# One region of rows per expert in a routed feed-forward kernel: slots from running bases, one tile list per layer, tiles moved in place at register addresses

## The edit

The two buffers in DRAM become one, `rowbuf`, with a region of 16 tiles for each expert and one more. A row's slot is now its rank plus a base per expert, to which each batch's counts are added. After the last batch of a layer, `slot_list` builds one list of tiles and their experts, in which partition n works out tile n; two products with the identity turn it into a row. SyncE reads tile numbers from the list into registers, eight at a time, and loads and stores each tile alone, the result over its input. The buffer is cleared in 17 transfers of 1 MB, 9 ahead of layer 1 and 8 ahead of layer 3. Gating of layer 3 takes the three largest logits directly, and their softmax weights are worked out for all batches inside the expert loop. The copies of the first weights run two tiles ahead, in four buffers in both layers. The constants of layer 6 are prepared with those of layer 4, ahead of layer 3's expert loop, and batches 1 to 3 are normalised in layer 4's periods 1, 5, 8 instead of 0, 4, 8. The diff is cut; most of its removed lines are left out, since they stand in the kernel above.

```diff
 SLOT_TILES = {l: -(-(T * TOPK[l] + MOE[l][0] - 1) // BODY) * BODY for l in MOE}
-RING = {l: 8 // MOE[l][1] for l in MOE}
-LIMIT = {l: [min(SLOT_TILES[l], (512 * TOPK[l] * (b + 1) + MOE[l][0] * (P - 1)) // P) for b in range(B)] for l in MOE}
+RING = 4
+LATE = (1, 5, 8)
+REGION = T
 GRID = 16
 TAB = 4 * GRID + 1 + D
 COMP = 32
...
+        w1s = {1: [e_sb[:, 0:512], e_sb[:, 512:1024], eT[:, 0:512], eT[:, 512:1024]], 3: [tile_of_(e_sb, i, 256) for i in range(4)]}
...
+        NR = 17 * REGION
+        rowbuf = nc.dram_tensor("rowbuf", (NR * P, D), F32, kind="Internal").ap()
...
+            sp.wait_ge(s_set, 8)
+            NZ = 16 * P
+            def clear(l, i):
+                load(s_zero[l], rowbuf[i * NZ:(i + 1) * NZ].rearrange("(p a r) f -> p a (r f)", p=P, r=GT),
+                     zero[:, :].unsqueeze(1).to_broadcast([P, NZ // (P * GT), GT * P]))
+            for i in range(9):
+                clear(1, i)
+            def tiles_of(i):
+                _, values = nc.values_load_multi_w_load_instructions(at_list[0:1, bass.ds(i * BODY, BODY)], engines=(mybir.EngineType.SP,), min_val=0, max_val=NR - 1,
+                                                                     skip_runtime_bounds_check_because="minimums on the chip bound them")
+                return values
+            def tile_load(at, u):
+                sp.dma_start(tile_of(xs, u), rowbuf[bass.ds(at * P, P)]).then_inc(s_xs[u // GT], 16)
+            def tile_store(at, u):
+                sp.dma_start(rowbuf[bass.ds(at * P, P)], tile_of(ys, u)).then_inc(s_ys[u // GT], 16)
...
+                if l == 1:
+                    for i in range(9, 17):
+                        clear(3, i)
+                sp.wait_ge(s_es, 1 if l == 1 else 2)
+                now = tiles_of(0)
                 sp.wait_ge(s_sc_x, gather_before[l] + 16 * T * TOPK[l])
-                for r in range(2):
-                    group_load(l, r, r)
+                for u in range(BODY):
+                    tile_load(now[u], u)
                 for i in range(1, SLOT_TILES[l] // BODY):
-                    for r in range(2):
-                        sp.wait_ge(s_xt, i * BODY + (tb - BODY + GT * (r + 1)))
-                        group_load(l, i * 2 + r, r)
-                        sp.wait_ge(s_yb, i * BODY + (tb - BODY + GT * (r + 1)))
-                        group_store(l, i * 2 + (r - 2), r)
-                for r in range(2):
-                    sp.wait_ge(s_yb, tb + SLOT_TILES[l] - BODY + GT * (r + 1))
-                    group_store(l, SLOT_TILES[l] // GT - 2 + r, r)
+                    after = tiles_of(i)
+                    for u in range(BODY):
+                        sp.wait_ge(s_xt, tb + (i - 1) * BODY + u + 1)
+                        tile_load(after[u], u)
+                        sp.wait_ge(s_yb, tb + (i - 1) * BODY + u + 1)
+                        tile_store(now[u], u)
+                    now = after
+                for u in range(BODY):
+                    sp.wait_ge(s_yb, tb + SLOT_TILES[l] - BODY + u + 1)
+                    tile_store(now[u], u)
...
+                if b == 0 and part == 0:
+                    pool.wait_ge(s_zero[l], loads[s_zero[l].name])
...
+                        nc.gpsimd.indirect_dma_start(rowbuf[0:MOE[l][0] * REGION * P], bass.IndirectOffsetOnAxis(slots[:, k * T + t:k * T + t + 1], 0), tile_of(xn_all, t), None).then_inc(s_sc_x, 16)
...
+                if b == 0 and part == 0:
...
+                        pool.wait_ge(s_ys[r], 16 * GT * (tile_before[l] + SLOT_TILES[l]) // BODY)
...
+                        nc.gpsimd.indirect_dma_start(tile_of(yg[l][b], w * K + k), None, rowbuf[0:MOE[l][0] * REGION * P], bass.IndirectOffsetOnAxis(slots[:, c:c + 1], 0)).then_inc(s_gat[b], 16)
...
                 for w in range(W):
+                    t = b * W + w
+                    v.max(tile_of(top, t, 8), tile_of(lg3, t, E))
                 dve.drain()
                 for w in range(W):
+                    t = b * W + w
+                    v.max_index(tile_of(top_i, w, 8), tile_of(top, t, 8), tile_of(lg3, t, E))
                 dve.drain()
                 v.tensor_copy(top_f[:, :], top_i[:, :])
+                dve.drain()
+                ranked = top_f[:, :].rearrange("p (w k) -> p k w", w=W)[:, 0:3]
+                chosen = choice[:, :].rearrange("p (k w e) -> p k w e", k=3, w=W)
                 for k in range(3):
+                    v.tensor_tensor(chosen[:, k], iota[:, :].unsqueeze(1).to_broadcast(w_), ranked[:, k].unsqueeze(2).to_broadcast(w_), ALU.is_equal)
+                dve.drain()
+                v.tensor_reduce(gsel[:, 0:W * E], choice[:, :].rearrange("p (k n) -> p n k", k=3), AX_X, ALU.add).then_inc(s_sel, 1)
             def route(l, b):
                 E = MOE[l][0]
+                K, n = TOPK[l], W * E
+                if b == 0:
+                    v.tensor_copy(base[:, 0:E], base0[:, 0:E])
+                    dve.drain()
                 dve.wait_ge(s_rank, (b + 1) if l == 1 else B + b + 1)
+                placed = rank_bank(l, b)
+                v.tensor_tensor(slot_at[:, 0:n].rearrange("p (w e) -> p w e", w=W), placed[:, 0:n].rearrange("p (w e) -> p w e", w=W),
+                                base[:, 0:E].unsqueeze(1).to_broadcast([P, W, E]), ALU.add)
+                dve.drain()
+                v.tensor_tensor(slot_k[:, 0:K * n].rearrange("p (k n) -> p k n", k=K), choice[:, 0:K * n].rearrange("p (k n) -> p k n", k=K),
+                                slot_at[:, 0:n].unsqueeze(1).to_broadcast([P, K, n]), ALU.mult)
+                v.tensor_tensor(base[:, 0:E], base[:, 0:E], placed[:, n:n + E], ALU.add).then_inc(s_rk, 1)
                 dve.drain()
                 v.tensor_reduce(slot_f[:, 0:K * W], slot_k[:, 0:K * n].rearrange("p (t e) -> p t e", e=E), AX_X, ALU.add)
                 dve.drain()
                 v.tensor_copy(slots[:, :].rearrange("p (k t) -> p k t", k=3)[:, 0:K, b * W:(b + 1) * W],
                               slot_f[:, 0:K * W].rearrange("p (k w) -> p k w", k=K)).then_inc(s_slot, 1)
+            def slot_list(l):
+                E, NS = MOE[l][0], SLOT_TILES[l]
+                many = cmp_[0:NS, 0:E * 16].rearrange("p (e m) -> p e m", e=E)
+                summed = cmp_[0:NS, 0:E * E].rearrange("p (e f) -> p e f", e=E)
+                v.tensor_tensor(count[0:NS, 0:E], base[0:NS, 0:E], base0[0:NS, 0:E], ALU.subtract)
+                dve.drain()
+                v.tensor_tensor(many, count[0:NS, 0:E].unsqueeze(2).to_broadcast([NS, E, 16]), full[0:NS, :].unsqueeze(1).to_broadcast([NS, E, 16]), ALU.is_gt)
+                dve.drain()
+                v.tensor_reduce(ntile[0:NS, 0:E], many, AX_X, ALU.add)
+                dve.drain()
+                v.tensor_tensor(summed, ntile[0:NS, 0:E].unsqueeze(1).to_broadcast([NS, E, E]),
+                                upto[:, :].rearrange("p (e f) -> p e f", e=16)[0:NS, 0:E, 0:E], ALU.mult)
+                dve.drain()
+                v.tensor_reduce(ends[0:NS, 0:E], summed, AX_X, ALU.add)
+                dve.drain()
+                v.tensor_scalar(reach[0:NS, 0:E], ends[0:NS, 0:E], number[0:NS, 0:1], None, ALU.is_le)
+                dve.drain()
+                v.tensor_tensor(reach[0:NS, E:2 * E], reach[0:NS, 0:E], ntile[0:NS, 0:E], ALU.mult)
+                dve.drain()
+                v.tensor_reduce(at_f[0:NS, 0:2], reach[0:NS, 0:2 * E].rearrange("p (i e) -> p i e", i=2), AX_X, ALU.add)
+                dve.drain()
+                v.tensor_scalar(of_f[0:NS, 0:1], at_f[0:NS, 0:1], float(E - 1), None, ALU.min)
+                v.tensor_scalar(at_f[0:NS, 1:2], at_f[0:NS, 1:2], -1.0, number[0:NS, 0:1], ALU.mult, ALU.add)
+                dve.drain()
+                v.scalar_tensor_tensor(of_f[0:NS, 1:2], at_f[0:NS, 0:1], float(REGION), at_f[0:NS, 1:2], ALU.mult, ALU.add).then_inc(s_tl, 1)
+                dve.wait_ge(s_tlP, 1 if l == 1 else 2)
+                v.tensor_copy(es_late[:, 2:NS + 2], list_bank(l)[0:1, 0:NS])
+                v.tensor_copy(at_list[:, 0:NS], list_bank(l)[0:1, 64:64 + NS]).then_inc(s_es, 1)
+            def gate_weights(stage):
+                tops = top[:, :].rearrange("p (t k) -> p t k", k=8)[:, :, 0:3]
+                gk_ = gk[:, :].rearrange("p (k t) -> p t k", k=3)
+                if stage == 0:
+                    v.tensor_tensor(gk_, tops, tops[:, :, 0:1].to_broadcast([P, T, 3]), ALU.subtract).then_inc(s_gsub, 1)
+                    return
+                dve.wait_ge(s_gexp, 1)
+                v.tensor_reduce(gred[:, 0:T], gk_, AX_X, ALU.add)
+                dve.drain()
+                v.tensor_scalar(gred[:, 0:T], gred[:, 0:T], 1e-12, None, ALU.max)
+                dve.drain()
+                v.reciprocal(gred[:, 0:T], gred[:, 0:T])
+                dve.drain()
+                v.tensor_tensor(gk_, gk_, gred[:, 0:T].unsqueeze(2).to_broadcast([P, T, 3]), ALU.mult)
...
                 E, C = MOE[l]
+                tb, n = tile_before[l], MOE[l][1] * P
```

(125 more changed lines are left out.)

153 lines of the change are left out of this document (22 added, 131 removed).

## The program it belongs to

```python
def _L0_ffn_ref(x, gate_w, gate_b, expert_bias, w1, b1, w2, b2):      # layer 1 of the kernel
    gate_logits = jnp.einsum('bsd,ed->bse', x, gate_w) + gate_b + expert_bias
    top_idx = jnp.argmax(gate_logits, axis=-1)
    out = jnp.zeros_like(x)
    for e in range(NUM_EXPERTS):                                      # 8 experts, 128 -> 512 -> 128
        mask = (top_idx == e)[..., None].astype(x.dtype)
        h = jax.nn.relu(jnp.einsum('bsd,df->bsf', x, w1[e]) + b1[e])
        y = jnp.einsum('bsf,fd->bsd', h, w2[e]) + b2[e]
        out = out + mask * y
    return out

def _L1_ffn_ref(x, gate, W1, b1, W2, b2):                             # layer 3 of the kernel
    N_EXPERTS = 16
    TOP_K = int(N_EXPERTS * 0.2)                                      # 3
    EPS = 1e-12
    raw_gate = jax.nn.softmax(jnp.einsum('btd,de->bte', x, gate), axis=-1)
    _, topk_idx = jax.lax.top_k(raw_gate, TOP_K)
    mask = jax.nn.one_hot(topk_idx, raw_gate.shape[-1], dtype=raw_gate.dtype).sum(axis=2)
    gate_topk = mask * raw_gate
    gate_topk = gate_topk / jnp.maximum(jnp.sum(jnp.abs(gate_topk), axis=-1, keepdims=True), EPS)
    hidden = jax.nn.relu(jnp.einsum('btd,edh->bteh', x, W1) + b1)     # 128 -> 256
    expert_out = jnp.einsum('bteh,ehd->bted', hidden, W2) + b2
    return jnp.einsum('bte,bted->btd', gate_topk, expert_out)

x = x + _L0_xattn_ref(_layernorm(x), ctx_1024, ...)                   # layer 0
x = x + _L0_ffn_ref(_layernorm(x), ...)                               # layer 1
x = x + _L1_xattn_ref(_layernorm(x), ctx_1024, ctx_1024, ...)         # layer 2
x = x + _L1_ffn_ref(_layernorm(x), ...)                               # layer 3
x = x + _L2_xattn_ref(...); x = x + _L2_ffn_ref(...)                  # layers 4 and 5
x = x + _L3_xattn_ref(...); x = x + _L3_ffn_ref(...)                  # layers 6 and 7
```

## Baseline

| | before |
|---|---|
| time, median of 3 (us) | 722.39 (721.73 to 722.48) |
| the profiled execution: its own time / its span (us) | 721.83 / 720.0 |
| busy: PE / DVE / ACT / POOL (us) | 456.4 / 379.8 / 240.7 / 210.8 |
| mean granted TensorE clock | 0.758 |
| routing of layer 1, 96 to 144 us: PE / DVE / POOL busy | 25.3 / 29.6 / 17.2 |
| expert loop of layer 1, 144 to 209 us: PE / DVE / ACT busy | 55.3 / 31.4 / 34.9 |
| last routing and the scatters of layer 3, 296 to 374 us: PE / DVE / POOL busy | 27.9 / 45.1 / 51.8 |
| expert loop of layer 3, 374 to 458 us: PE / DVE / ACT busy | 75.4 / 33.1 / 52.3 |
| all scatters, 64 of them, on POOL | 65.2, mean 1.019 each |
| transfers `h_sb<-xbuf` / `ybuf<-h_sb`, 22 each, to landing | 2.9 / 2.3 |
| DMA moved, 36 to 72 us / 72 to 96 us (GB/s) | 234 / 0 |

### Its profile

One profiled execution on the slowest core, in us unless ns is written; L12 is line 12 of the kernel. 1 busy time (PEld: TensorE's weight loads), 2 busy tenths in 40 slices (PEclk: granted clock), 3 DMA queues, 4 the chain that ended last, 5 costly groups with the idle time before them and its releaser, 6 DMA issues.

```text
span 720.0 us, 9588 instructions
## 1 busy us (share of the span) xinstructions
PE 456.4 (63%) x2674; PEld 367.4 (51%) x2674; DVE 379.8 (53%) x1353; ACT 240.7 (33%) x637; POOL 210.8 (29%) x268
## 2 busy tenths in 40 slices
PE   1935764687851688432549999205579999987070
PEld 1934453386851466432328888202457776874050
DVE  1343556535532766667713444125676567845856
ACT  0011100155531545120026766112335665553123
POOL 3010133300006310447740000377642035433002
PEclk9965555599995989555559999655777999997555
DMA  6494000111128000001113333111100000000001
GB/s 182 87 302 165 0 12 19 58 32 43 46 84 277 19 1 1 22 23 51 48 62 104 103 106 103 52 48 48 43 16 0 1 2 1 1 1 0 0 1 59
DMA packets 56044, 40.04 MB, mean 56 GB/s; under 512 B 9044, under 2 KB 50982, under 8 KB 55863
## 3 DMA queue, kind: packets, MB, share of 16 engines
q1 hardware_dynamic: 51894, 31.02, 14.5%
q0 software_dynamic: 4096, 8.40, 3.9%
HBM read 24.19 MB, written 15.20 MB: 55 GB/s over the span
## 4 chain that ended last, share of the span: by engine, by line
PE 42%; DVE 18%; POOL 14%; issue 10%; ACT 6%; DVEq 6%; DMA 3%; SPq 1%; ACTq 0%; POOLq 0%
PE bank L1768 7%; PE bank L1781 6%; POOL xbuf L473 6%; PE bank L1656 5%; PE bank L1672 3%; POOL vZ L485 3%; ACT xn L1306 2%; POOL rstd L461 2%; PE bank L1661 2%; PE bank L1538 2%; PE bank L1644 2%; POOL h_sb L485 2%; DVE stats L580 1%; PE bank L1924 1%; DVEq L1069 1%
## 5 line engine op out<-in xcount | busy, mean ns | idle before, releaser
L473 POOL DMA_INDIRECT xbuf<-h_sb,slots x64 | 65.2, 1019 | 59.6 <-DVE slots L900 42.1
L1390 ACT ACTIVATE r<-bank,b 128x128 f32<-128x128 f32 x224 | 67.5, 365 | 37.2 <-PE bank L1768 37.0
L1768 PE MATMUL bank<-on,e_sb 128*128 128x128 f32 x448 | 69.2, 288 | 8.9 <-DVE e_sb L1042 6.4
L1781 PE MATMUL bank<-wall,r 128*128 x448 | 68.6, 285 | 0.9 <-ACT r L1390 0.5
L1768 PEld LDWEIGHTS bank<-on,e_sb 128*128 128x128 f32 x448 | 59.3, 198 | 13.5 <-DVE e_sb L1042 9.6
L485 POOL DMA_INDIRECT vZ<-ybuf,slots x40 | 38.5, 964 | 87.1 <-DMA ybuf<-h_sb 75.1
L1034 DVE TENSOR_TENSOR h_sb<-bank,b2all 128x128 f32<-128x128 f32 x88 | 25.6, 290 | 71.5 <-PE bank L1781 71.3
L460 POOL TENSOR_SCALAR nmr<-mv 128x4 f32<-128x4 f32 x32 | 8.0, 249 | 188.5 <-DVE veps L587 184.2
L1644 PE MATMUL bank<-ident,xn 128*128 128x128 f32 x64 | 13.2, 341 | 77.5 <-ACT xn L1306 77.3
L1781 PEld LDWEIGHTS bank<-wall,r 128*128 128x128 f32 x448 | 57.3, 192 | 3.0 <-issue 1.6
L1306 ACT ACTIVATE xn<-x,nmr,rstd 128x128 f32<-128x128 f32 x64 | 26.3, 482 | 73.4 <-POOL nmr L463 73.4
(11 more groups left out here) (275 smaller groups left out, 965.5 us busy)
## 6 DMA issues: line engine op xcount, KB each, us to landing
wall<-in_w SPq DMA_DIRECT2D x4, 2048.0 KB, 12.2
h_sb<-xbuf SPq DMA_DIRECT2D x22, 256.0 KB, 2.9
ybuf<-h_sb SPq DMA_DIRECT2D x22, 256.0 KB, 2.3
xbuf<-zero SPq DMA_DIRECT2D x16, 256.0 KB, 3.7
x<-in_x SPq DMA_DIRECT2D x4, 256.0 KB, 4.1
xbuf<-h_sb,slots POOLq DMA_INDIRECT x64, 2.2
b2all<-in_L_ffn_b SPq DMA_DIRECT2D x1, 1024.0 KB, 16.5
out<-h_sb SPq DMA_DIRECT2D x4, 256.0 KB, 2.3
```

The costliest lines, as they stand in the source:

```text
L473: nc.gpsimd.indirect_dma_start(xbuf[0:LIMIT[l][b] * P], bass.IndirectOffsetOnAxis(slots[:, k * T + t:k * T + t + 1], 0), tile_of(xn_all, t ...
L1390: i = a.activation(hT[:, (u % 2) * 512 + c * P:(u % 2) * 512 + (c + 1) * P], bank[2 + u % 2][:, c * P:(c + 1) * P], ACT.Relu, bias=b1[l][: ...
L1768: h = mm(tile_of(bank[2 + u % 2], c), w1s[:, (u % R) * n + c * P:(u % R) * n + (c + 1) * P], tile_of(xsT, u % 2), start=True, stop=True)
L1781: y = mm(bank[6 + u % 2][:, 0:P], hT[:, (u % 2) * 512 + c * P:(u % 2) * 512 + (c + 1) * P], wall[:, bass.ds(e * n + (WHALF + c * P), P)], ...
```

## Timing with the edit

Faster: a run takes 6.0% less time than it did.

| | before | after |
|---|---|---|
| time, median (us) | 722.43 | 678.26 |
| ratio, with its 95% interval | | 0.9398 (0.9366 to 0.943) |
| the profiled execution: its own time / its span (us) | 721.83 / 720.0 | 676.92 / 675.1 |
| busy: PE / DVE / ACT / POOL (us) | 456.4 / 379.8 / 240.7 / 210.8 | 448.4 / 342.2 / 241.4 / 208.7 |
| mean granted TensorE clock | 0.758 | 0.780 |

The kernel is 6.0% faster, 44 us; the forecast was 24 us. The median is of ten executions; two of them, of 1,464.3 and 686.2 us, count as slow and are not in the ratio, and what made the first so long was not looked into. Both spans can be cut at the same four events: the first hidden product of layer 1's expert loop, the issue of its last store, the start of layer 3's last scatter, and the issue of the last store of its loop.

The account below looks back on a forecast made before the run. Limits: VectorE's chain in layer 1's routing, GpSimd's scatter train in layer 3, TensorE in layer 1's expert loop. Terms -12 - 10 - 7 + 5, about 24 us less, gave 698 us, range 682 to 716.

Parts of the forecast that it names:

- Layer 1's routing: Four VectorE routing turns each lose about 4.2 us, the one list gives back about 4.5: about 12 us less.
- Layer 3's routing: GpSimd's train of 36 scatters keeps its length but starts earlier, routing and softmax leaving batches 0 and 1's path: 10 us less.
- Layer 1's expert loop: TensorE is the limit; four weight buffers and the moved preparation of layer 6 take off about 7 us.
- Layer 3's expert loop: SyncE issues two transfers per tile, with address arithmetic, list reads and some three tiles of lead: 5 us more.
- The strongest counter case: Register-address issue over 0.9 us makes SyncE the limit; layer 3's loop grows over 35 us; 730 us with slow landings.
- The clearing: The larger clearing of the buffer was expected to fit ahead of the first scatter; no size given.

## Review

### Why the forecast had the direction right and the size too small

**The main cause.** The gain comes chiefly from small dependent operations that left VectorE's path in the turns of routing: the recurrence that allotted tiles batch by batch, and the list of tiles made anew in every turn. With this bookkeeping put back alone, its results unused, the changed kernel took 714.12 us instead of 678.26, which is 36 us. The traces, where it is 37.6 us, put 33 of them in the two routings and the two expert loops, and 4 behind layer 3 at a lower clock (0.74 instead of 0.77); and the bookkeeping as put back is some 0.3 us a turn heavier than the old one was. With that, the softmax ahead of layer 3's choice, the old copies of weights and the preparation of layer 6 in layer 1's loop put back together, it took 732.17 us, 54 more. That is 10 us over the kernel before the change: 54 - 10 is the measured 44. The 10 us are not all a price of what is left of the change (regions, a transfer per tile at a register address, one list, the larger clearing, the order of layer 4's norms). By the traces 4.6 of them stand ahead of layer 1's loop (the new list beside the old ones, and the heavier turns), 4.5 in the stage of layer 3's loop, and 3.8 in layers 4 to 7 at a slightly lower clock. The single parts add up to 62 us and together make 54, so they overlap by some 8 us; the traces of the stages ahead of layer 4 say the same, 60 us against 52.

**Layer 1's routing: forecast 12 us less, measured 14.2.** The step was four turns shortened by 4.2 us, less 4.5 for the one list. By the rows a turn went from 5.33 to 1.05 us, 4.3 less, and the one list takes 3.4 us: 4 x 4.3 - 3.4 is 13.8. The bookkeeping put back delayed this loop by 19.4 us, 5.4 of it by the list alone; that is more than four times 4.3, in part because each of its four turns is 0.33 us longer than an old one. The mechanism was right and the two sizes nearly so. By the Trainium skill, page "VectorE: DVE Perf Modes", section "The TRN2 errata — SBUF-src ops pay a fixed extra latency per instruction", a float32 `tensor_tensor` over N elements takes (N + 151)/0.96 ns, measured there on adds of 512 and 2,048 elements. The trace agrees at smaller sizes, with 0.19 us for 32 elements and 0.22 to 0.23 for 64. Dependent operations of 8 to 64 elements followed each other here every 0.22 to 0.31 us.

**Layer 3's routing: forecast 10 us less, measured 18.9. This is the term that failed most.** The forecast said that the train of 36 scatters on GpSimd keeps its length and starts earlier, because routing and the softmax leave the path of batches 0 and 1. That path was the right one. Its price, about 10 us, was given as one figure with no terms behind it, and it was too small: the train starts 17.0 us earlier within this stage and is 1.8 us shorter. All the bookkeeping put back took 11.9 us of this stage back: it lengthened the two turns ahead of the train by 4.1 and 4.5 us. The softmax put back alone took 6.7. Its trip over ScalarE had cost VectorE 3.2 and 4.4 us of waiting, the second because the exponential stood behind a norm in ScalarE's order. The two make 18.6 of the 18.9; with all four parts back together the stage grew by 17.7.

The list of tiles has a part in this that the forecast did not name. In layer 3 it compares 64 tiles with 16 experts on one partition, in two operations of 1.2 us, and takes 3.2 us and not 1.3. Put back alone it gave 4.7 us in this stage, but VectorE was not what the next turn waited for: with its work done it stood idle for 7.4 us until TensorE had the next rows. Beside these operations GpSimd was slower, as in the kernel before, where the train's first scatter took 1.79 us; it takes 1.08 in the change.

```profile
322.54 1.20 DVE L903 TENSOR_TENSOR A<-number,ends 1x1024 f32<-1x1024 f32 x1
322.90 1.79 POOL L473 DMA_INDIRECT xbuf<-h_sb,slots  x1 [3.93 <-DVE slots L900]
```

**Layer 1's expert loop: forecast 7 us less, measured 12.3.** The forecast named both causes, moved preparation and waits for copied weights, and counted them too low. It had 4.9 us of waits for copied weights and gave the preparation no figure of its own. The preparation put back alone made the loop 6.1 us longer, the old copies alone 8.5, all four parts together 12.5. TensorE had been idle for 8.4 of 64.7 us and now is for 1.6 of 52.4: this loop, bound by TensorE, gained the removed work (5.5 us) and nearly all of the idle time (6.7 us).

**Layer 3's expert loop: forecast 5 us more, measured 1.5 more for the stage.** The 1.5 us are 1.1 ahead of the loop (its first hidden product comes 7.0 us after the start of the last scatter instead of 5.9) and 0.3 in it. SyncE's issue at a register address costs at most 0.5 us and a pair of transfers 1.0, less than the 1.27 us of a tile. With the four old parts in place the loop took 84.7 us instead of 80.9: 3.8 us, near the forecast. TensorE waited 3.1 us for tiles in it, and its waits for copied weights grew by 2.3; which of the two made the 3.8 us was not separated. The forecast left out that the lead of two tiles for the copied weights also helps here; with it taken away the loop went from 81.2 to 83.7 us. So loss and gain nearly cancel. The strongest counter case, an issue of over 0.9 us that makes SyncE the limit, did not come.

**The clearing.** It was expected to fit ahead of the first scatter, and does: the first scatter starts at 99.8 us instead of 102.4, with 17 transfers of 1 MB instead of 16 of 256 KB, and VectorE's first turn of routing at 98.5 us instead of 98.1, so that up to there the larger clearing costs 0.4 us at most. It was not tried alone, nor were the new order of layer 4's norms and the addressing by regions.

**The steps that failed.** The terms of layer 3's routing (10 for 18.9 us) and of layer 1's expert loop (7 for 12.3) hold 14 of the 21 us by which the traces miss the forecast; layer 3's expert loop (a loss of 5 for 1.5) and layer 1's routing (12 for 14.2) hold nearly 6, and the rest is layers 4 to 7. All four erred to the same side, so nothing cancelled.

### What to carry to other kernels

Count a chain of small operations by their number, 0.22 to 0.31 us for each dependent one here, and look for those that stand behind the result as well as ahead of it: in layer 1 the list behind the slots delayed every next turn by its full 1.3 us. Size each stage from its own rows, since the same lines of code took 1.3 us in one layer and 3.2 us in the other, and ask of each stage which engine is waited for there. Check a put-back against the old rows: here its turn was 0.33 us longer than the old one. Before moving work into a wait, see how much of the wait is left: the preparations hid under the scatters in the change, and stuck out by 4 us once routing was slow again.

### What the runs showed of the hardware

**The granted clock in a stretch of light work differs from run to run, and with it the time.** Between two norms of layer 4 the same code runs in all these kernels. In the change it took 20.2 us at a mean granted clock of 0.76; with the old copies of weights put back, which do not reach into it, 24.5 us at 0.56. The busy time of PE goes from 11.91 to 18.06 us for the same 60 instructions. Of after, and then of the run with the old copies:

```profile
455.00:475.00 20.00, 11.91 (x60) 8.67 (x60) 12.18 (x35) 6.79 (x13) 12.79 (x15) 0.76 0.15 39
```

```profile
467.00:491.00 24.00, 18.06 (x60) 12.99 (x60) 12.11 (x34) 6.79 (x13) 12.46 (x15) 0.56 0.13 33
```

The clock has two levels, 1.2 and 2.4 GHz, and a mean between them is a mix. In both runs the 25 us after the last store of layer 3's loop held gathers and no work of TensorE (clock 0.58 and 0.55), and the 18 us behind them 8.8 and 8.7 us of it (0.69 in both). The Trainium skill, page "TensorE: Matmul & The Clock Gate", section "What's actually happening", says that the throttled state is the default and activity releases it; the rows agree, with 0.58 where TensorE had no work (412 to 437 us) and 1.00 where it was busy for 33.6 of 34 us (521 to 555 us), but do not settle why one run was released earlier than the other. Over all eight traces layers 4 to 7 took 259.0 to 262.6 us at a mean clock of 0.77, 263.6 at 0.75 and 266.7 to 268.4 at 0.74, with 157.4 to 157.8 us of work on VectorE in each. Apart from the one of 1,464 us, executions of the changed kernel alone lay between 676 and 686 us, at mean clocks of 0.785 to 0.766, those of 684 us and more all at 0.768 or less. A difference of up to some 6 us between two of these kernels can therefore go with the clock, and the stages read from the traces are the surer measure.

**An issue at a register address cost no more than one at a fixed address.** The issue itself took 0.33 us for a tile of 64 KB at a register address and 0.36 us for four tiles at a fixed one, with 0.5 us from one issue to the next where the queue caught up.

**GpSimd's scatters took longer beside some operations of VectorE.** Most scatters of layer 3 took 0.96 us. In the traces of before, of the change and of the runs with the bookkeeping, the list alone and the softmax, every one of over 1.2 us overlapped either a `tensor_tensor` of 1,024 elements on one partition and the reduction behind it (1.21 to 1.92 us) or a run of `tensor_tensor` of 128x512 (1.27 to 1.50 us). What the two engines share is not shown by these runs.
